# Out projections five batches late, norms in one pass, and the context scaled by ScalarE and masked by GpSimd

## The diff under test

On TensorE the out projection of a batch comes five steps behind (three before), so that the loop holds those of batches 0 and 1 alone and the other six stand after it, each in a PSUM bank that is free by then. In the steps below five v is projected before the y and x transposes instead of after the attention. The loop ends one step earlier and the last step is written out in another order. The high and low parts of the silu get a buffer for every batch, the gated output four. Both norms subtract the mean and multiply by the power in one instruction, with no offset. The second norm of all batches but the last is applied by GpSimd instead of ScalarE. Scaling the context is split from masking it: ScalarE scales, GpSimd masks. The first norm's statistics are taken batch by batch in the loop. For the last two batches the silu is ScalarE's own function, in place of tanh, an affine and a product.

```diff
+    LAG = 5
-        s_hi = sb("s_hi", [P, 2, C, N], F32R)
-        o_g = sb("o_g", [P, 2, T, D])
+        s_hi = sb("s_hi", [P, B, C, N], F32R)
+        o_g = sb("o_g", [P, 4, T, D])
+        out_bank = {b: ps_v for b in range(L - LAG + 1)}
+        out_bank.update({L - 4: ps_k, L - 3: halves(ps_t), L - 2: ps_q, L - 1: ps_v})
...
             # TensorE
-            for b in range(1, B):
+            for b in range(1, L):
                 project_k(b)
                 transpose_q(b - 1)
-                if b >= 3:
+                if b < LAG:
+                    project_v(b)
+                else:
                     pe.wait_ge(v_done, b)
-                    project_out(b - 3, ps_v)
+                    project_out(b - LAG)
                 if b >= 2:
                     transpose_y(b - 2)
-                if b < L:
-                    transpose_x(b + 1)
-                attend_both(b - 1)
-                project_v(b)
+                transpose_x(b + 1)
+                attend(b - 1)
+                if b >= LAG:
+                    project_v(b)
                 transpose_ek(b)
                 project_q(b)
                 context(b)
...
+            project_k(L)
+            transpose_q(L - 1)
+            transpose_y(L - 2)
+            project_q(L)
+            project_v(L)
+            transpose_ek(L)
+            attend(L - 1)
             transpose_q(L)
+            context(L)
+            pe.wait_ge(v_done, B)
+            project_out(L - 5)
+            attend(L)
+            pe.wait_ge(ek_done, 2 * B)
+            project_out(L - 4)
             transpose_y(L - 1)
...
+            project_out(L - 3)
+            project_out(L - 2)
...
+            transpose_y_last()
+            project_out(L - 1)
+            project_out_last(0)
+            project_out_last(1)
...
             # VectorE
-            def mask_context(b):
-                    dve.scalar_tensor_tensor(out=ctx_bd[:, h, :, 0:DH],
-                                             in0=ps_c[:, h, :].rearrange("p (j d) -> p j d", d=DH),
-                                             scalar=krec[:, h:h + 1], in1=head_mask[:, :, 0:DH],
-                                             op0=ALU.mult, op1=ALU.mult).then_inc(ctx_bd_done, 1)
-            def offset_y(b):
-                dve.wait_ge(rstd2_done, b + 1)
-                dve.scalar_tensor_tensor(out=nmr2[:, :], in0=mv2[:, :, 0], scalar=-1.0, in1=rstd2[:, :],
-                                         op0=ALU.mult, op1=ALU.mult).then_inc(nmr2_done, 1)
...
+            for b in range(1, B):
+                k_max(b)
...
+                if b + 3 < B:
+                    stats_x(b + 3)
+                if b == L:
+                    break
+                if b >= LAG:
+                    gate_o(b - LAG)
+                split_x(b + 1)
+                scale_y(b - 1)
+                stats_y(b - 1)
+                k_reciprocal(b)
+                variance_y(b - 1)
+                if b >= 2:
+                    silu(b - 2)
+                q_max(b)
+                q_shift(b)
+                if b >= 2:
+                    split_s(b - 2)
...
             # ScalarE
+            def scale_context(b):
...
+                for h in range(C):
+                    nc.scalar.activation(ctx_s[:, h, :], ps_c[:, h, :], ACT.Identity,
+                                         scale=krec[:, h:h + 1]).then_inc(ctx_s_done, 1)
-                normalise_y(b - 1)
+            nc.scalar.preload_act_table(ACT.Silu)
...
             # GpSimd
+            def normalise_y(b):
...
+                    ins = nc.gpsimd.tensor_scalar(yhat[:, t, :], y[:, t, :], mv2[:, t, 0:1], rstd2[:, t:t + 1],
+                                                  ALU.subtract, ALU.mult)
+            def mask_context(b):
...
+                nc.gpsimd.tensor_tensor(ctx_bd[:, :, :, 0:DH],
+                                        ctx_s[:, :, :].rearrange("p c (j d) -> p c j d", d=DH),
+                                        head_mask[:, :, 0:DH].unsqueeze(1).to_broadcast([P, C, HC, DH]),
+                                        ALU.mult).then_inc(ctx_bd_done, 1)
+            for b in range(1, L):
+                mask_context(b - 1)
+                if b == 1:
+                    power_x(3)
+                if b + 2 < B:
+                    normalise_x(b + 2)
+                if b + 3 < B:
+                    power_x(b + 3)
...
+                else:
+                    residual(b - 2)
+                if b > LAG:
+                    add_residual(b - LAG - 1)
+                power_y(b - 1)
+                normalise_y(b - 1)
+            mask_context(L - 1)
+            residual(L - 2)
+            residual(L - 1)
+            add_residual(L - LAG - 1)
+            mask_context(L)
+            power_y(L - 1)
+            normalise_y(L - 1)
+            residual(L)
+            add_residual(L - 5)
+            power_y(L)
...
+            for b in range(L - 4, L):
+                add_residual(b)
```

More of the change, by code:

```diff
@@ L211, in row @@
                     ins = mm(dst, coef[:, c:c + 1].to_broadcast([P, P]), w_raw[n][:, c, :],
-                             start=(c == 0), stop=False)
+                             start=(first and c == 0), stop=(c == C - 1))
                 return ins
@@ L227, in row_qv, with project_k0_hi, project_k0_lo @@
                 pe.wait_ge(inv_done, 1)
-                row(n, dst)
-                mm(dst, inv_row[:, :], bqv_row[:, k, :], start=False, stop=True).then_inc(u_mm[n], 1)
+                mm(dst, inv_row[:, :], bqv_row[:, k, :], start=True, stop=False)
+                row(n, dst, False).then_inc(u_mm[n], 1)
+            def project_k0_hi():
+                pe.wait_ge(xt_hi_done, 1)
+                for c in range(C):
+                    pe.wait_ge(w_hi_done["k"], c + 1)
+                    for h in range(C):
+                        mm(ps_k[:, h, :], w_hi["k"][:, c, h * P:(h + 1) * P], xt_hi[:, 0, c, :],
+                           start=(c == 0 and h == 0), stop=False, skip_group_check=True)
+                pe.wait_ge(xt_lo_done, 1)
+                for c in range(C):
+                    for h in range(C):
+                        mm(ps_k[:, h, :], w_hi["k"][:, c, h * P:(h + 1) * P], xt_lo[:, 0, c, :],
+                           start=False, stop=False, skip_group_check=True)
+            def project_k0_lo():
+                for c in range(C):
+                    pe.wait_ge(w_lo_done["k"], c + 1)
+                    for h in range(C):
+                        ins = mm(ps_k[:, h, :], w_lo["k"][:, c, h * P:(h + 1) * P], xt_hi[:, 0, c, :],
+                                 start=False, stop=(c == C - 1), skip_group_check=True)
+                ins.then_inc(k_mm, 1)
             def project_k(b):
@@ L248, in project_k, with project_tok @@
                 ins.then_inc(k_mm, 1)
-            def project_tok(dst, hi, lo, n, t):
+            def project_tok(dst, hi, lo, n):
                 for c in range(C):
-                    mm(dst[:, t, :], hi(c), w_hi[n][:, c, :], start=(c == 0), stop=False)
-                    mm(dst[:, t, :], hi(c), w_lo[n][:, c, :], start=False, stop=False)
+                    mm(dst, hi(c), w_hi[n][:, c, :], start=(c == 0), stop=False)
                 for c in range(C):
-                    ins = mm(dst[:, t, :], lo(c), w_hi[n][:, c, :], start=False, stop=(c == C - 1))
+                    mm(dst, lo(c), w_hi[n][:, c, :], start=False, stop=False)
+                for c in range(C):
+                    ins = mm(dst, hi(c), w_lo[n][:, c, :], start=False, stop=(c == C - 1))
                 return ins
@@ L321, in context, with attend @@
                 ins.then_inc(ctx_mm, 1)
[L323 to L329, removed]
+            def attend(b):
                 pe.wait_ge(eq_done, b + 1)
-                pe.wait_ge(ctx_bd_done, 2 * (b + 1))
+                pe.wait_ge(ctx_bd_done, b + 1)
                 if b == 0:
                     pe.wait_ge(den_done, 2)
-                attend(b, 0)
-                ins = attend(b, 1)
-                ins.then_inc(y_mm, 1)
+                for t in range(T):
+                    for h in range(C):
+                        ins = mm(ps_y[:, t, h * HC * W:(h + 1) * HC * W], eq[:, h, t * P:(t + 1) * P],
+                                 ctx_bd[:, h, :, :], start=True, stop=True)
+                    if t == T - 1 or b == L:
+                        ins.then_inc(y_mm, 1)
             def transpose_y(b):
-                pe.wait_ge(yhat_done, 2 * (b + 1))
+                pe.wait_ge(yhat_done, b + 1)
                 if b == 0:
@@ L357, in project_out, with transpose_y_last, project_out_last @@
                     toks = slice(t * P, (t + 1) * P)
-                    ins = project_tok(dst, lambda c: s_hi[:, b % 2, c, toks],
-                                      lambda c: s_lo[:, b % 2, c, toks], "o", t)
+                    ins = project_tok(out_bank[b][:, t, :], lambda c: s_hi[:, b, c, toks],
```

(192 more changed lines are left out.)

316 lines of the change are left out of this document (111 added, 205 removed).

## The computation

```python
xn = layer_norm(x, norm_g, norm_b)
q, k, v = xn @ Wq + bq, xn @ Wk + bk, xn @ Wv + bv          # as (B, T, H, dh)
q = softmax(q, axis=-1)                                     # over the head's 16 columns
k = softmax(k, axis=1)                                      # over the tokens
ctx = einsum('bnhd,bnhl->bhdl', k, v)
y = einsum('bnhd,bhdl->bnhl', q, ctx).reshape(B, T, D)
scale, shift = split(silu(emb) @ emb_W + emb_b, 2)
h = layer_norm(y, sn_g, sn_b) * (1.0 + scale) + shift
return x + gate_msa * (silu(h) @ out_W + out_b)
```

## The kernel as it stood

| | us |
|---|---|
| median of 3 runs (lowest to highest) | 110.8 (110.48 to 110.92) |
| the profiled execution, its own time | 110.2 |
| its span in the profile | 108.3 |
| PE busy | 91.7 (85%) |
| DVE busy | 79.0 (73%) |
| ACT busy | 58.8 (54%) |
| POOL busy | 46.2 (43%) |

### Its profile

How to read it: one execution, slowest core, us unless ns; L and a number is a source line. 1 busy time by engine, 2 the same in 40 slices (tenths; PEclk the granted TensorE clock), 3 DMA queues, 4 the chain that set the end, 5 groups by cost and what they waited for, 6 DMA issues and landing times.

```text
span 108.3 us, 2055 instructions
## 1 busy us (share of the span) xinstructions
PE 91.7 (85%) x698; PEld 85.4 (79%) x698; DVE 79.0 (73%) x217; ACT 58.8 (54%) x129; POOL 46.2 (43%) x64
## 2 busy tenths in 40 slices
PE   6997889979968999999999999999999949154560
PEld 6975689969958998998999899899989929052540
DVE  0529999599883997689499768958886895840851
ACT  3206465063149765965796577569659657306400
POOL 6122413700799670854349074612724450240040
PEclk9999999999999999999999999999999999995555
DMA  2999970000000000110020002002000200002005
GB/s 72 307 314 368 416 319 8 0 3 0 0 0 6 0 0 3 66 37 0 0 97 3 0 6 97 0 0 98 2 6 0 97 0 0 0 0 97 0 0 194
DMA packets 4187, 7.08 MB, mean 65 GB/s; under 512 B 465, under 2 KB 1873, under 8 KB 4050
## 3 DMA queue, kind: packets, MB, share of 16 engines
q1 hardware_dynamic: 4032, 6.95, 17.8%
q10 hardware_dynamic: 146, 0.02, 0.1%
HBM read 4.87 MB, written 2.10 MB: 64 GB/s over the span
## 4 chain that ended last, share of the span: by engine, by line
PE 36%; issue 22%; DVE 17%; POOL 15%; DMA 5%; POOLq 1%; SPq 1%; ACT 1%; DVEq 0%
DMA x_all<-in_x 5%; PE ps_v L253 4%; POOL x_all L887 4%; PE ps_y L319 3%; POOL rstd L863 3%; PE ps_v L256 3%; PE ps_v L254 3%; PE ps_y L325 3%; DVE st L441 3%; POOL xhat L869 3%; PE ps_x L304 2%; POOL x_all L881 2%; PE ps_x L203 2%; PE ps_k L243 2%; PE ps_q L253 2%
## 5 line engine op out<-in xcount | busy, mean ns | idle before, releaser
L887 POOL TENSOR_TENSOR x_all<-o_g,x_all 128x512 f32<-128x512 f32 x7 | 9.0, 1279 | 24.2 <-DVE o_g L563 24.2
L863 POOL TENSOR_TENSOR rstd<-ve,minus_half 128x2 f32<-128x2 f32 x8 | 5.7, 708 | 15.2 <-DVE ve L540 15.2
L855 POOL TENSOR_TENSOR rstd<-ve,minus_half 128x2 f32<-128x2 f32 (+2 forms) x4 | 4.1, 1018 | 15.5 <-DVE ve L450 15.5
L881 POOL TENSOR_TENSOR x_all<-x_all,gob 128x512 f32<-128x512 f32 x8 | 10.3, 1289 | 0.6
L769 ACT ACTIVATE yhat<-y,nmr,rstd 128x256 f32<-128x256 f32 x14 | 7.7, 594 | 4.8 <-DVE nmr L544 4.8
L762 ACT ACTIVATE eq<-ps_x 128x512 f32<-128x512 f32 x8 | 4.8, 597 | 10.0 <-PE ps_x L304 10.0
L441 DVE BATCH_NORM_STATS2 st<-x_all 128x6 f32<-128x256 f32 x16 | 5.7, 413 | 5.9 <-DMA x_all<-in_x 5.9
L243 PE MATMUL ps_k<-xt_hi,wk_hi 128*128 128x256 f32 x32 | 8.9, 301 | 0.5 <-DVE xt_lo L466 0.5
L466 DVE TENSOR_TENSOR xt_lo<-ps_x,xt_hi 128x512 fp32r<-128x512 f32 x8 | 5.5, 688 | 5.2 <-ACT xt_hi L731 5.2
L869 POOL TENSOR_SCALAR xhat<-x_all,rstd,nmr 128x256 f32<-128x256 f32 x14 | 8.2, 595 | 2.2 <-DVE nmr L459 2.2
L253 PE MATMUL ps_v<-wv_hi,xt_hi 128*128 128x256 f32 x32 | 9.0, 302 | 0.0
(11 more groups left out here) (141 smaller groups left out, 288.6 us busy)
## 6 DMA issues: line engine op xcount, KB each, us to landing
out<-x_all SPq DMA_DIRECT2D x7, 256.0 KB, 2.0
x_all<-in_x SPq DMA_DIRECT2D x1, 1024.0 KB, 9.2
gate_bc<-in_cond SPq DMA_DIRECT2D x1, 1024.0 KB, 10.0
x_all<-in_x SPq DMA_DIRECT2D x2, 256.0 KB, 3.9
emb_sb<-in_emb_W SPq DMA_DIRECT2D x1, 512.0 KB, 6.1
x_all<-in_x SPq DMA_DIRECT2D x1, 512.0 KB, 7.0
wk_raw<-in_Wk SPq DMA_DIRECT2D x1, 256.0 KB, 3.1
wv_raw<-in_Wv SPq DMA_DIRECT2D x1, 256.0 KB, 4.9
```

The lines of the kernel that those rows point to most:

```text
L863: nc.gpsimd.tensor_tensor(rstd2[:, :], ve2[:, :], minus_half[:, 0:T], ALU.pow).then_inc(rstd2_done, 1)
L881: nc.gpsimd.tensor_tensor(x_all[:, b, :, :], x_all[:, b, :, :], gob[:, :].unsqueeze(1).to_broadcast([P, T, D]), ALU.add).then_inc(xres_don ...
L887: nc.gpsimd.tensor_tensor(x_all[:, b, :, :], o_g[:, b % 2, :, :], x_all[:, b, :, :], ALU.add).then_inc(res_done, 1)
```

## Forecast, written ahead of the run

TensorE was taken to set the loop's pace and latency to bound the end; 110.8 us less 3 by the last step's start and 3 at the end gave about 104.8 us, range 102.0 to 108.5.

## Measured

The edit cost 3.9% of the run time.

The changed kernel takes 115.2 us (median; 114.3 to 115.3 us) where the kernel before takes 110.7 us: a ratio of 1.039, with an interval of 1.034 to 1.045. It is slower; 104.8 us had been forecast.

The account below looks back on a forecast made before the run.

Parts of the forecast that it names:

- shorter norms: In the loop: with statistics taken batch by batch, they remove waits like the 0.95 us for q in step 2.
- The way to slower: GpSimd, given second norm, mask and a power per batch, is late every step: 10.3 us, end gains nothing, about 114 us; 0.08.
- The loop: TensorE sets the pace at 9.75 us a step; after the change about 9.1 us, and 9.6 for steps 5 and 6.
- ScalarE's chain: In steps 2 to 4: high part of x, tanh, affine, two copies, then context; helps limit the step, about 9.1 us.
- VectorE's chain to the shifted q: In steps 2 to 4: takes over from TensorE together with ScalarE's chain, at about 9.1 us a step.
- The end gives 3 us: From the last step's start: 30.7 us becomes about 28, as six out projections, some 8 us of PE, fill waits.
- two waits foreseen as risks: At the end: TensorE may idle some 3 us before the last y transposes; four residual additions stand after the last norm.
- the clock may still fall: At the end: TensorE's possible idling of some 3 us before the last y transposes may lower the clock; no size given.

## Review

### Why the prediction was wrong

**The main cause.** The new one-pass norm subtracts the mean and then multiplies, and on GpSimd that instruction takes 1.23 us for 128x256 where the old one, multiply and add, took 0.60 us. 28 of them stand on GpSimd, 14 of them newly moved there, and its busy time rose from 46 to 83 us. With nothing changed but the subtraction, to an addition (the adding form), GpSimd is busy for 63 us, so that 20 us of the rise are the subtraction, and the changed kernel took 104.8 us in place of 115.2 us, in one execution beside 110.2 us of the kernel before; with multiply and add in place of subtract and multiply it took 105.6 us, 0.960 of the kernel before (0.951 to 0.969). The kernel before with its norm of x alone made to subtract took 1.030 of its time (1.019 to 1.042). The change without its subtraction on GpSimd is thus a gain of some 5 us, and the subtraction costs 9 to 10 us. The kernels of these runs leave out the negated mean, or the offset, that a norm without a subtraction needs, and its small cost with it.

**The step that failed: shorter norms.** The prediction counted the norms as shorter, since an offset falls away, and gave GpSimd no term in the sum. It took the new form at the old one's price although no row of the kernel before shows a subtraction of a scalar on GpSimd: its only norm there, that of x, multiplies and adds. In place of nothing the subtraction cost 20 us of GpSimd's time and 9 to 10 us of the kernel's. The Trainium skill's "GPSIMD Engine Reference", section 4.1 (Engine selection), calls elementwise work with one input roughly line-rate on GpSimd. The trace agrees roughly for the adding form (0.56 us, where VectorE takes 0.41 us for a subtracting norm of the same shape) and not for the subtracting one (1.23 us). VectorE's norm in the changed kernel:

```profile
L682 DVE TENSOR_SCALAR yhat_l<-y,mv,rstd 128x256 f32<-128x256 f32 x1 | 0.4, 414 | 0.2 <-POOL rstd L851 0.2
```

**The way to slower was named, with the wrong shape.** The prediction's way to slower was that GpSimd, with the second norm, the mask and the powers, becomes late in every step: 10.3 us a step, 114 us, at a chance of 0.08. GpSimd did become late, but a middle step only kept its length (9.69 us for 9.75); the loss lies ahead of the loop (1.2 us), in its first steps, where the norms come late (0.9 us), and at the end (1.8 us). It was not the number of GpSimd's instructions: with the same list and the adding form a step takes 8.91 us. The chance was too low because the doubt was put on the count of instructions, and not on the unmeasured price of one of them.

**The loop: TensorE sets the pace before, and ScalarE's chain takes over at about 9.1 us a step without the out projection.** Right in mechanism, and visible only once the subtraction is gone: with the adding form a middle step takes 8.91 us, and in each of steps 2 to 4 TensorE waits 0.9 us for ScalarE's copy of v. VectorE's chain to the shifted q, named beside it, was the limit only when the second norm was put back on ScalarE, where the offset stands ahead of it. Up to the last step's start 3 us of gain were estimated; with the adding form it is 4.8 us (the last step begins at 72.73 us, before at 77.56).

**The end gives 3 us.** Mis-sized. Even with the adding form, the time from the last step's start is 30.0 us, 0.8 us less than the 30.7 us before, and not the 28 forecast. The late out projections do fill it, with TensorE busy for 20.0 us of it, but two waits foreseen as risks are there in full. TensorE stands 3.1 us before the last full transpose of y, because the low part of an earlier batch's silu is in VectorE's queue behind the last batch's statistics. And the last batch's result waits 1.15 us for the residual addition of the batch before. A third wait was not foreseen: the low part of the last half of the silu takes 1.40 us, where that of the half before takes 0.43 us; it began 0.16 us after a residual addition of 1.27 us on GpSimd, and TensorE waits 1.2 us for it. The timeline of the kernel with the adding form shows both at its very end:

```profile
95.72 1.27 POOL L886 TENSOR_TENSOR x_all<-o_g,x_all 128x512 f32<-128x512 f32 x1 [1.29 <-DVE o_g L565]
95.88 1.40 DVE L588 TENSOR_TENSOR s_lo<-s_f,s_hi 128x256 fp32r<-128x256 f32 x1
...
97.80 0.41 DVE L595 TENSOR_TENSOR o_g<-ps_x,gate_bc 128x256 f32<-128x256 f32 x1
97.95 1.27 POOL L886 TENSOR_TENSOR x_all<-o_g,x_all 128x512 f32<-128x512 f32 x1 [0.96 <-DVE o_g L565]
99.36 0.42 DVE L601 TENSOR_TENSOR x_all<-o_g,x_all 128x256 f32<-128x256 f32 x1 [1.15 <-POOL x_all L886]
```

In the changed kernel TensorE's wait before the last full transpose of y is 4.5 us and not 3.1, since the second norm of batch 6, at 2.44 us, holds back the y of batch 7 by 0.7 us, whose statistics come ahead of that low part, and an addition of a constant to the variances takes 0.89 us there in place of 0.17. The prediction had said that the clock may still fall. After the 4.5 us the granted clock is 0.56 from 97.7 to 101.2 us, near the lower of its two levels (1.2 GHz), and the next two out projections take 4.5 us; with the adding form it stays at 1.00 (2.4 GHz) behind the 3.1 us, and they take 3.0 us.

That the adding form ended at the forecast 104.8 us is partly luck: the time up to the last step gave 1.8 us more than estimated, and the end 2.2 us less.

### What to carry to other kernels

Before an instruction is moved to an engine or given another operation, look for a row of that operation with those operand kinds on that engine; if there is none, its price is an unknown of the sum, and a one-operation swap on the same tiles measures it. Here a norm written as multiply and add, or as an addition of the negated mean, would be the form to try on GpSimd; with the offset or the negation that it needs, no run shows its time in the changed kernel. When an engine is relieved and the time does not fall, look at what stands in its queue ahead of the result that the next engine waits for: with GpSimd busy for 6.4 us of a 10.5 us step, the order of its queue still set the step.

### What the hardware showed that was not expected

The price is that of subtracting a scalar per partition as the first of two operations, not of every subtraction: with two tensors as inputs GpSimd subtracts as quickly as it adds. In the changed kernel the low part of a weight is 128x512 in 1.29 us, as is the residual's addition (1.28 us):

```profile
L916 POOL TENSOR_TENSOR wq_lo<-wq_f,wq_hi 128x512 fp32r<-128x512 f32 x1 | 1.3, 1291 | 6.4 <-ACT wq_hi L708 6.4
```

With a scalar, add first or multiply first takes 0.56 us for 128x256, and subtract first 1.23 us. On VectorE the subtracting form is quick, 0.41 us for the same shape. Why GpSimd is slow at it no run shows.

VectorE's smallest instructions can take as long as a GpSimd instruction beside them. The addition of a constant to 128x2 variances took 0.17 us in the kernel before, 0.54 us in the mean after, and 0.89 us at the end of the changed kernel, where it ended with GpSimd's addition (timeline):

```profile
95.68 1.26 POOL L886 TENSOR_TENSOR x_all<-o_g,x_all 128x512 f32<-128x512 f32 x1
...
96.07 0.89 DVE L549 TENSOR_SCALAR ve<-mv 128x2 f32<-128x2 f32 x1
```

The first ends at 96.94 us and the second at 96.96 us. The Trainium skill's "SBUF — State Buffer", section "SBUF: two separate sides", says that VectorE and GpSimd share a pair of ports under an exclusive lock, held for a whole instruction, which VectorE's instruction takes in a two-port mode or with two inputs in SBUF. The ends of these two agree with that, and so does the low part of 1.40 us above, which has two inputs in SBUF and ends 0.3 us after the addition on GpSimd that began ahead of it; in which mode the addition to the variances ran no trace shows.
